# Moving the output norms of the last five retention sequences into attention's steps 5 to 40

### Which function is being tuned?

```python
ln = lambda t: (t - mean(t)) / sqrt(var(t) + 1e-5)          # over the 128 columns of a row
# retention: per sequence
n = ln(x); q = n @ Wq.T + bq; k = n @ Wk.T + bk; v = n @ Wv.T
x = x + ln(((q @ k.T) * D) @ v)            # D[i, j] = 0.96875 ** (i - j) for i >= j, else 0
y = ln(x)                                  # the stream that the two layers work on
for l in range(2):
    h = shift_token(y)                     # second half of the columns, one row later
    q, k, v = split(h @ wqkv[l])           # 8 heads of 64
    q, k = rotary_xpos(l2norm(q) * qs[l], l2norm(k) * ks[l])
    y = y + local_attention(q, k, v) @ wo[l]        # windows of 64, each looks at itself and the one before
    a, g = split((ln(shift_token(y)) * lg[l] + lb[l]) @ w1[l] + b1[l])
    y = y + (a * gelu(g)) @ w2[l] + b2[l]
return x + ln(y)
```

### Which lines change?

Sequences 11 to 15 (`LATE` = 11, 20 tiles of 128 rows) no longer have their output norms in the retention pipeline. ScalarE copies their raw outputs from PSUM to their rows of `xf` in one instruction per sequence. VectorE and GpSimd then work out both norms inside attention's steps 5 to 40 of layer 0: moments of the raw rows (steps 5 to 9), roots by Newton steps on VectorE (10 to 13), the affine step on GpSimd, two tiles a step (14 to 23), the sum into `x1` and the moments of the sum on VectorE (16 to 26), roots (27 to 30) and the last affine step on GpSimd (31 to 40). Retention has one step fewer, GpSimd's `roots` is gone, and GpSimd's program is retention steps 0 to 15 followed by attention's steps 1 to 4. In layer 0 the attention steps are written out up to step 40, and the loop begins with sequence 10. The loads of the FFN weights are issued by SyncE instead of ScalarE.

```diff
--- before.py
+++ after.py
-RET_LAST = SEQS + 5
-ROOTS_FROM = SEQS
+RET_LAST = SEQS + 4
+LATE = 11
+LATE_TILES = (SEQS - LATE) * TILES
+LATE_STATS, LATE_ROOTS, LATE_ADDS, LATE_ROOTS2, LATE_NORMS = 5, 10, 14, 27, 31
+LOOP_FROM = (10, 1)
...
-    for j in range(begun, TILES + 1):
+    for j in range(begun, LOOP_FROM[layer] * TILES + 1):
         body(Tile(layer, 0, j))
-    with eng.Fori(1, SEQS - 1) as b:
+    with eng.Fori(LOOP_FROM[layer], SEQS - 1) as b:
...
+        l_flat = e_tmp[:, :, :].rearrange("p a n -> p (a n)")
+        l_stats = l_flat[:, 0:6 * LATE_TILES].rearrange("p (n k) -> p n k", k=6)
+        l_mv = l_flat[:, 6 * LATE_TILES:8 * LATE_TILES].rearrange("p (n k) -> p n k", k=2)
+        l_v, l_half, l_tmp = (l_flat[:, k * LATE_TILES:(k + 1) * LATE_TILES] for k in (8, 9, 10))
+        l_y = [l_flat[:, k * LATE_TILES:(k + 1) * LATE_TILES] for k in (11, 12)]
+        l_mean = [l_flat[:, k * LATE_TILES:(k + 1) * LATE_TILES] for k in (13, 14)]
...
-            return slice(0 if n < SEQS else TILES, TILES if n < 3 else 3 * TILES)
+            return slice(0, TILES if n < 3 else 3 * TILES if n - 3 < LATE else 2 * TILES)
...
-                        if t.at(4):
+                        if t.at(4) and l:
                             sp.wait_ge(stream, SEQS * (l + 1))
+                        if t.at(LOOP_FROM[0] * TILES) and not l:
+                            sp.wait_ge(stream, SEQS * (l + 1))
+                        if t.at(4 if l else 2 * TILES):
+                            load_ffn(l)
...
+                if not t.layer and isinstance(t.n, int):
+                    late_rows(t.n)
                 normalise_p(t.back(2), 1)
+
+            def late_rows(n):
+
+
+                for kind, at in enumerate((LATE_ADDS, LATE_NORMS)):
+                    first = 2 * (n - at)
+                    if 0 <= first < LATE_TILES:
+                        if not first:
+                            pool.wait_ge(l_scal, kind + 1)
+                        for i in (first, first + 1):
+                            row = LATE * TILES + i
+                            last = nc.gpsimd.tensor_scalar(xf[:, row, :], (x1 if kind else xf)[:, row, :], l_y[kind][:, i:i + 1],
+                                                           l_mean[kind][:, i:i + 1], ALU.mult, ALU.add)
+                        if not kind:
+                            last.then_inc(l_on, 1)
+                        elif i % TILES == TILES - 1:
+                            last.then_inc(stream, 1)
...
-            def roots(n):
-
-
-                k = n - ROOTS_FROM + 1
-                j = slice(TILES, 3 * TILES)
-                v, b, mean2, r = var[:, n % 2, j], nbias[:, n % 2, j], r_st[:, n % 2, j, 2], r_st[:, n % 2, j, 1]
-                pool.wait_ge(var_ready, n + 1)
-                nc.gpsimd.tensor_tensor(v, v, ret_c[:, 10:18], ALU.mult).then_inc(r_scaled, 1)
-                pool.wait_ge(r_scaled, k)
-                nc.gpsimd.tensor_tensor(v, v, ret_c[:, 2:10], ALU.add).then_inc(r_eps, 1)
-                pool.wait_ge(r_eps, k)
-                pool.wait_ge(on_ready, min(n - 4, SEQS))
-                nc.gpsimd.tensor_tensor(r, v, minus_half8[:, :], ALU.pow).then_inc(r_root, 1)
-                pool.wait_ge(r_root, k)
-                nc.gpsimd.tensor_tensor(b, mean2, r, ALU.mult).then_inc(r_nm, 1)
-                pool.wait_ge(r_nm, k)
-                nc.gpsimd.tensor_tensor(b, b, minus_half8[:, :], ALU.mult).then_inc(scal_ready, 1)
...
+                pool.wait_ge(scal_ready, n + 1)
+                if n > 2:
+                    pool.wait_ge(ret_w_done, n - 2)
+                affine(xn_r[n % 3], x1[:, n * TILES:(n + 1) * TILES, :], n, 0).then_inc(xn_ready, 1)
+                last_norm(n)
+                add(n)
...
-                if 0 <= n - 3 < SEQS:
+                if 0 <= n - 3 < LATE:
...
-            for n in range(RET_LAST):
-                if n == SEQS:
-                    sums(Tile(0, 0, 0))
-                    ret(n)
-                    scale(Tile(0, 0, 0))
-                    last_norm(n)
-                    add(n)
-                elif n == SEQS + 2:
-                    sums(Tile(0, 0, 1))
-                    add(n - 1)
-                    scale(Tile(0, 0, 1))
-                    normalise_p(Tile(0, 0, 0), 0)
-                    ret(n)
-                    normalise_p(Tile(0, 0, 0), 1)
-                    last_norm(n)
-                    sums(Tile(0, 0, 2))
-                    add(n)
-                    scale(Tile(0, 0, 2))
-                    normalise_p(Tile(0, 0, 1), 0)
-                    normalise_p(Tile(0, 0, 1), 1)
-                else:
-                    ret(n)
-                    if n > SEQS:
-                        last_norm(n)
-                if n == SEQS + 3:
-                    step(Tile(0, 0, 4))
+            for n in range(SEQS):
+                ret(n)
+            for k in (1, 2, 3, 4):
+                step(Tile(0, 0, k))
...
-                if t.at(4):
-                    if t.layer:
-                        act.wait_ge(stream, SEQS * (t.layer + 1))
-                    load_ffn(t.layer)
...
+            def raw(r):
+
+
+                act.wait_ge(ret_o_done, r + 1)
+                nc.scalar.activation(xf[:, r * TILES:(r + 1) * TILES, :], ps[:, ret_bank(r), :].rearrange("p (t d) -> p t d", t=TILES),
+                                     ACT.Copy).then_inc(on_ready, 1)
...
-                if 0 <= n - 4 < SEQS:
+                if 0 <= n - 4 < LATE:
...
+                if 0 <= n - 3 - LATE < SEQS - 1 - LATE:
+                    raw(n - 3)
+                if n < SEQS:
                     squared_diff(n)
-                if n < ROOTS_FROM:
                     act.wait_ge(var_ready, n + 1)
...
-                    squared_diff(n)
+                    raw(SEQS - 1)
                     squares(Tile(0, 0, 2))
                     evict(Tile(0, 0, 3))
                 if n == SEQS + 3:
                     exponents(Tile(0, 0, 3))
-                    squared_diff(n)
                     step(Tile(0, 0, 4))
-                if n == SEQS + 4:
-                    squared_diff(n)
 
...
-                if 0 <= n - 3 < SEQS:
+                if 0 <= n - 3 < LATE:
...
+                    if r > LATE:
+                        dve.wait_ge(ret_o_done, r)
...
+            def late_newton(kind):
+
+                return Newton(dve, nc, l_newt, NEWTON_STEPS * kind, l_v, l_half, l_y[kind], l_tmp)
+
+            def late_stats(kind, tiles):
+
+
+                for i in tiles:
+                    if i % TILES == 0 and not kind:
+                        dve.wait_ge(on_ready, LATE + i // TILES + 1)
+                if kind:
+                    dve.wait_ge(l_sum, tiles[-1] // 2 + 1)
+                if tiles[0] == 0:
+                    if kind:
+                        dve.wait_ge(l_newt, NEWTON_STEPS)
+                        dve.wait_ge(l_scal, 1)
+                    else:
+                        dve.wait_ge(ret_o_done, SEQS)
+                for i in tiles:
+                    nc.vector.bn_stats(l_stats[:, i, :], (x1 if kind else xf)[:, LATE * TILES + i, :]).then_inc(l_st, 1)
+
+            def late_aggr(kind, tiles):
+
+                dve.wait_ge(l_st, LATE_TILES * kind + tiles[-1] + 1)
+                for i in tiles:
+                    last = nc.vector.bn_aggr(l_mv[:, i, :], l_stats[:, i, :])
+                last.then_inc(l_aggr, 1)
+
+            def late_sums(tiles):
+
+                dve.wait_ge(l_on, tiles[-1] // 2 + 1)
+                rows = slice(LATE * TILES + tiles[0], LATE * TILES + tiles[-1] + 1)
+                nc.vector.tensor_tensor(x1[:, rows, :], x1[:, rows, :], xf[:, rows, :], ALU.add).then_inc(l_sum, 1)
+
+            def late_roots(kind, k):
+
+
+                newton = late_newton(kind)
+                if k == 0:
+                    dve.wait_ge(l_aggr, LATE_TILES // TILES if not kind else LATE_TILES // TILES + LATE_TILES // 2)
+                    nc.vector.tensor_scalar(l_v, l_mv[:, :, 1], EPS if kind else ret_c[:, 1:2], None, ALU.add).then_inc(l_eps, 1)
+                    dve.wait_ge(l_eps, kind + 1)
+                    newton.seed()
+                    newton.guess()
+                    return
+                newton.square(k - 1)
+                newton.times_v(k - 1)
+                newton.update(k - 1)
+                if k == NEWTON:
+                    dve.wait_ge(l_newt, NEWTON_STEPS * (kind + 1))
+                    nc.vector.scalar_tensor_tensor(out=l_mean[kind], in0=l_mv[:, :, 0], scalar=-1.0, in1=l_y[kind],
+                                                   op0=ALU.mult, op1=ALU.mult).then_inc(l_scal, 1)
+
+            def late_work(n):
+
+
+                if 0 <= n - LATE_STATS < LATE_TILES // TILES:
+                    first = (n - LATE_STATS) * TILES
+                    late_stats(0, range(first, first + TILES))
+                for kind, at in enumerate((LATE_ROOTS, LATE_ROOTS2)):
+                    if at <= n <= at + NEWTON:
```

(68 more changed lines are left out.)

### Where does the old version spend its time?

How to read it: one execution, slowest core, us unless ns; L and a number is a source line. 1 busy time by engine, 2 the same in 40 slices (tenths; PEclk the granted TensorE clock), 3 DMA queues, 4 the chain that set the end, 5 groups by cost and what they waited for, 6 DMA issues and landing times.

```text
span 1427.1 us, 44460 instructions
## 1 busy us (share of the span) xinstructions
PE 1362.1 (95%) x15023; PEld 1097.3 (77%) x15023; DVE 1067.2 (75%) x3098; ACT 1182.2 (83%) x3863; POOL 1043.9 (73%) x980
## 2 busy tenths in 40 slices
PE   7987899999999999989998999999999999999997
PEld 6976677777777777777886777777777777777786
DVE  5876788888888888874546788888887888874666
ACT  5766899999999999985565999999999999985685
POOL 5878888888788878782323888788878887883575
PEclk9999999999999999999999999999999999999999
DMA  4101111111111111101000211111111111100012
GB/s 156 53 9 42 33 35 40 34 41 36 39 35 38 35 35 38 34 20 40 1 0 21 56 36 37 34 40 33 43 34 40 33 39 34 41 20 1 23 37 59
DMA packets 73758, 52.00 MB, mean 36 GB/s; under 512 B 40060, under 2 KB 58464, under 8 KB 73696
## 3 DMA queue, kind: packets, MB, share of 16 engines
q1 hardware_dynamic: 70960, 48.64, 14.5%
q10 hardware_dynamic: 2736, 2.58, 0.6%
HBM read 9.26 MB, written 4.19 MB: 9 GB/s over the span
## 4 chain that ended last, share of the span: by engine, by line
PE 72%; ACT 14%; issue 5%; DVE 5%; POOL 3%; ACTq 0%; DMA 0%; DVEq 0%; POOLq 0%
PE ps L1609 13%; PE ps L1646 9%; PE ps L1765 8%; PE ps L1621 8%; ACT prob L731 8%; PE ps L1670 7%; PE ps L1690 6%; PE ps L1732 6%; PE ps L1785 4%; PE ps L1635 3%; PE ps L1710 2%; ACT sq L749 1%; ACT kT L789 1%; ACT va L795 1%; DVE u L1381 1%
## 5 line engine op out<-in xcount | busy, mean ns | idle before, releaser
L731 ACT ACTIVATE prob<-ps,smax 128x128 f32<-128x128 f32 x1024 | 366.7, 394 | 4.8 <-DVE smax L1267 4.8
L1273 DVE TENSOR_TENSOR sT<-ps,tab 128x512 f32<-128x512 f32 x512 | 325.7, 678 | 48.0 <-ACT sq L749 45.6
L529 POOL TENSOR_TENSOR prob<-prob,rsum 128x512 f32<-128x512 f32 x256 | 266.6, 1042 | 127.3 <-DVE rsum L1259 127.2
L514 POOL TENSOR_TENSOR qk_sum<-sT 128x1024 f32<-128x1024 f32 x128 | 303.1, 2368 | 49.5 <-DVE sT L1273 48.5
L1609 PE MATMUL ps<-wqkv_hl,hT 128*128 128x512 f32 x1152 | 331.4, 414 | 0.0
L522 POOL TENSOR_TENSOR qk_sum<-qk_sum,rn 128x512 f32<-128x512 f32 x256 | 262.1, 1046 | 34.2 <-DVE rn L1325 29.2
L731 ACT ACTIVATION_READ_ACCUMULATOR prob<-ps,smax 128x1 f32 x1024 | 240.4, 235 | 0.0
L1267 DVE TENSOR_REDUCE smax<-ps 128x4 f32<-128x512 f32 x256 | 174.7, 682 | 73.8 <-PE ps L1646 73.8
L1609 PEld LDWEIGHTS ps<-wqkv_hl,hT 128*128 128x128 f32 x1152 | 198.2, 190 | 29.1 <-issue 0.2
L740 ACT ACTIVATE pT<-ps 128x512 f32<-128x512 f32 x256 | 161.2, 630 | 66.2 <-PE ps L1621 65.9
L1621 PE MATMUL ps<-id_f,prob 128*128 128x128 f32 x1024 | 165.9, 285 | 8.8 <-POOL prob L529 7.3
(11 more groups left out here) (211 smaller groups left out, 2458.0 us busy)
## 6 DMA issues: line engine op xcount, KB each, us to landing
vb<-va SPq DMA_DIRECT2D x224, 128.0 KB, 2.3
x<-in_x_dram SPq DMA_DIRECT2D x16, 256.0 KB, 2.8
xpair<-xf SPq DMA_DIRECT2D x64, 64.0 KB
xpair<-xf SPq DMA_DIRECT2D x64, 63.5 KB
out_dram<-x SPq DMA_DIRECT2D x15, 256.0 KB, 2.3
wqkv_s<-in_wqkv_dram SPq DMA_DIRECT2D x1, 768.0 KB, 4.8
wqkv_s<-in_wqkv_dram ACTq DMA_DIRECT2D x1, 768.0 KB, 4.6
w_s<-in_w_dram ACTq DMA_DIRECT2D x2, 341.0 KB
```

Source lines behind the costliest of these rows:

```text
L514: nc.gpsimd.tensor_tensor(qk_sum[:, :, :], qk_c[:, :, :], qk_s[:, :, :], ALU.add).then_inc(summed, 1)
L529: nc.gpsimd.tensor_tensor(part, part, rsum[:, a * PAIRS:(a + 1) * PAIRS].unsqueeze(2).to_broadcast([P, PAIRS, P]), ALU.mult).then_inc(pn_r ...
L731: last = nc.scalar.activation(prob[:, j, :], ps[:, 3 + a, i * P:(i + 1) * P], ACT.Exp, bias=smax[:, j:j + 1], accum_out=psum_p[:, j:j + 1])
L1273: return nc.vector.tensor_tensor(dst[:, w, :].rearrange("p a (h d) -> p a h d", d=DH)[:, :, :, to:to + n], ps[:, w, :].rearrange("p a (h d ...
```

### How fast was the old version?

| | before |
|---|---|
| time, median of 3 runs | 1430.73 us (1430.21 to 1431.44) |
| the profiled execution: its time, its span | 1428.95 us, 1427.1 us |
| TensorE (PE) busy | 1362.1 us, 95% |
| TensorE weight load (PEld) | 1097.3 us, 77% |
| VectorE (DVE) | 1067.2 us, 75% |
| ScalarE (ACT) | 1182.2 us, 83% |
| GpSimd (POOL) | 1043.9 us, 73% |
| the chain of work that ended last, by engine | PE 72%, ACT 14%, issue 5%, DVE 5%, POOL 3% |

### Did it help?

The edit saved 0.54% of the run time.

| | before | after |
|---|---|---|
| time, median | 1430.22 us (1428.6 to 1431.44) | 1422.38 us (1421.44 to 1424.32) |
| ratio | | 0.9946, 95% interval 0.9932 to 0.996 |
| the profiled execution: its time, its span | 1428.95 us, 1427.1 us | 1421.44 us, 1419.6 us |
| VectorE busy | 1067.2 us, 75% | 1091.6 us, 77% |
| GpSimd busy | 1043.9 us, 73% | 1034.7 us, 73% |

The kernel is 0.54% faster, 7.8 us by the medians, where 13.7 were forecast. First the stretches that answer to the earlier trace rows: stretch, length, busy time of PE, PEld, DVE, ACT and POOL, then granted clock, DMA share and GB/s.

What follows compares the result with a forecast made beforehand. The prediction took TensorE to bound attention and a chain through GpSimd to bound the transition from retention. From 1430.7 us, 19 gained there and 5 lost in steps 5 to 40 gave 1417 us, range 1404 to 1428.

Steps and rivals of the forecast that it cites:

- The gain at the transition: From retention to attention: 23.8 us of work leaves GpSimd's chain, and TensorE's lost time there comes back, 19 us gained.
- The cost in steps 5 to 40: In attention, layer 0: GpSimd's 40 affine steps and VectorE's 40 moments, sums and roots are mostly absorbed, 5 us lost.
- The strongest way to the other side: In attention, VectorE's work before the maxima delays ScalarE 0.6 us in each of 36 steps: 1436 us; chance of slower 0.09.

### Why was the prediction right, and where it was not?

**The outcome.** 1417 us was forecast, with 1404 to 1428 as the range; 1422.4 was measured, 0.54% below before. The main cause, in two halves: the deferred norms freed 20.7 us at the transition from retention to attention (so far ahead is the trace after at attention's step 9), and 14 us of that were given back between attention's steps 10 and 40, because VectorE's root instructions and sums were held there by an instruction that GpSimd was running. With the same deferred work, but the roots and the sums at other places of VectorE's program, the kernel took 1409.6 us, 1.7% below before, and nothing was given back. That 1422.4 lies in the range is in part luck: the cost was nearly three times the one that was forecast, and a gain 1.7 us larger and a wide range took it up.

**The gain at the transition, forecast at 19 us: right in size, right only in part in its reason.** The prediction took GpSimd as the bound there, since its lines held 24.9% of the chain of waits from 80 to 190 us, lifted 23.8 us from it, and counted the 19 us from what TensorE lost there: 15 us idle, about 5 by the clock. This count came true, but not GpSimd as the one bound. With about 15 of the 28 us cut that those norms took of GpSimd, and the rest of the kernel left, only 6.0 us were gained; with VectorE's and ScalarE's share cut alone, 3.3; with both, 14.5, more than the two add up to. So when GpSimd got faster, VectorE and ScalarE held the chain, and the other way round; these two were only cut together. The last 6 us, up to 20.7, were not taken apart, and their cause stays open: the cuts left the order, the hand-overs and some 12.6 us of small GpSimd instructions in place (for each of five sequences six of 0.2 us and four of 0.3), which the change took away. Part of the gain is TensorE's clock: its granted clock was 0.89 from 90 to 150 us, where it was idle for 15 of 60 us, and is 1.00 after the change, where it is idle for 3.8; 0.89 over 60 us is some 13 us at the lower of its two levels, 1.2 GHz. How much of the 20.7 us that is, no run shows.

**The cost in steps 5 to 40, forecast at 5 us: the step that failed.** The prediction priced the added instructions by their undisturbed times and set them against some 19 us in 100 in which VectorE and GpSimd were each idle, "so most is absorbed". For the moments of the raw rows (steps 5 to 9) and the 40 affine steps on GpSimd, 18 us of work, this was right: they cost no step any time. The sums and roots it named beside the moments, without a price of their own, and these were what cost: 15 instructions of the roots, on 20 columns each, took 16.7 us instead of 2.6 (15 of 0.17), and ten sums into `x1` 11.5 instead of 4.2. They stood close behind the instruction that releases GpSimd's 2.36 us sum of q and k. So one root instruction in each of the eight root steps, and every second sum, began while that sum ran and waited for its end (1.6 to 2.3 us and 1.9 us each), and the maxima that ScalarE's exponentials wait for stood behind them. Steps 10 to 13 and 27 to 30 lost 5.5 us each time; steps 14 to 26, with the sums, 3.7; the last ten gave 0.9 back.

What told this apart from a VectorE that is merely full: the same instructions where GpSimd waits anyway took 0.17 to 0.18 us and the kernel 1412.4 us; at the old place, as reductions, 24 instead of 18 instructions, they took 0.19 us beside the running sum, and the kernel 1418.3 us.

The Trainium skill has this in SBUF — State Buffer, section Who interferes with whom: a VectorE instruction with two inputs in SBUF, or a tensor-scalar that runs in a two-port mode, shares a port with a GpSimd instruction that reads SBUF, whoever comes second waits for the whole instruction of the other, and a reduction never does. The traces here agree: two inputs in SBUF 2.26 us, tensor-scalar 1.62 us, reduction 0.19 us, all beside the same GpSimd sum, and that sum 2.58 instead of 2.36 us where VectorE's came first. In which mode the tensor-scalar ran, no trace shows.

**The strongest way to the other side** was that VectorE's added work delays the maxima, by 0.6 us in each of 36 steps. The place was right and the reason was not: it was 1.4 us a step, in the eight steps with roots, and in the others only where a sum met GpSimd.

**The written-out loop** cost nothing: steps 32 to 35 take 31.6 us written out, and 31.8 in the kernel before as a loop. Four steps of the changed kernel's own loop, behind step 40, take 31.8 to 31.9 us too, so the 0.9 us that the last ten steps gave back may come from there.

### What carries over to other kernels?

Idle shares of VectorE and GpSimd are not two free budgets: before placing VectorE work with two SBUF inputs, or a tensor-scalar, look in the timeline for what GpSimd runs at that place, and put it where GpSimd waits or just ahead of GpSimd's start, or write it as a reduction. A VectorE line whose mean is many times that of its neighbours of the same size can be a wait, though the profile counts it as busy. And where a chain alternates between engines, cutting the largest share buys little until the next ones are cut with it.

### What did the runs show of the hardware?

- A held VectorE instruction of 20 columns took 1.61 to 2.27 us instead of 0.17 in the changed kernel, all reported as busy, and ended 0.03 to 0.04 us after GpSimd's instruction. Scalar-tensor-tensor is held in the same way (1.57 us instead of 0.18, with the iterations written as reductions), which the trace of the changed kernel had not shown. The reductions of that run were not held, whether they began before GpSimd's sum or while it ran.
- The order of arrival decides: GpSimd's sum of q and k took 2.58 instead of 2.36 us in the five steps where VectorE's sum into `x1` (0.41 us) began first, and VectorE's took 1.86 to 1.89 us in the five where GpSimd's began first.
